# B times x with three real products, a root on GpSimd, and a new order of the row pipeline

**Profiler page.** One profiled execution on the slowest core, in us unless ns is written; L12 is line 12 of the kernel. 1 busy time (PEld: TensorE's weight loads), 2 busy tenths in 40 slices (PEclk: granted clock), 3 DMA queues, 4 the chain that ended last, 5 costly groups with the idle time before them and its releaser, 6 DMA issues. The chain is left out here.

```text
span 7333.7 us, 114417 instructions
## 1 busy us (share of the span) xinstructions
PE 6098.2 (83%) x32270; PEld 4401.6 (60%) x32270; DVE 6611.3 (90%) x14567; ACT 5929.9 (81%) x12025; POOL 2421.9 (33%) x1669
## 2 busy tenths in 40 slices
PE   6888878878878878788878878878888689999997
PEld 4555555555555555555555555555555478888886
DVE  8999999999999999999999999999999856666664
ACT  7889988988989889989888888989899655555553
POOL 2444444444444434444444434444444300000000
PEclk9999988999989989988999988989999899999998
DMA  6777877777778777877877877777777668888886
GB/s 130 169 168 165 168 159 166 167 162 168 165 162 167 165 160 165 168 159 168 167 161 168 168 159 167 165 162 166 167 167 167 142 147 201 203 202 202 201 202 136
DMA packets 1067145, 1232.54 MB, mean 168 GB/s; under 512 B 86608, under 2 KB 902736, under 8 KB 1033808
## 3 DMA queue, kind: packets, MB, share of 16 engines
q0 software_dynamic: 165888, 671.16, 49.3%
q1 hardware_dynamic: 900688, 554.81, 28.7%
HBM read 284.13 MB, written 270.53 MB: 76 GB/s over the span
## 5 line engine op out<-in xcount | busy, mean ns | idle before, releaser
L280 PE MATMUL ps_add<-prod_a,ident 128*128 128x512 f32 x2048 | 1246.0, 694 | 1036.9 <-DVE prod_b L705 1007.4
L280 PEld LDWEIGHTS ps_add<-prod_a,ident 128*128 128x128 f32 x2048 | 386.9, 222 | 1344.2 <-issue 1246.5
L280 PE MATMUL ps_add<-prod_b,ident 128*128 128x512 f32 x2048 | 1165.5, 653 | 0.0
L1201 ACT ACTIVATE y_t<-ps_z,vec 128x256 f32<-128x256 f32 x1056 | 499.3, 473 | 456.9 <-PE ps_z L1135 456.9
L280 PEld LDWEIGHTS ps_add<-prod_b,ident 128*128 128x128 f32 x2048 | 440.3, 215 | 595.2 <-issue 595.2
L1278 DVE TENSOR_TENSOR out_half<-x_block,ps_out 128x512 f32<-128x512 f32 x512 | 351.1, 687 | 484.4 <-PE ps_out L1103 476.6
L477 POOL TENSOR_TENSOR forget_prod<-forget 128x1024 f32<-128x1024 f32 x128 | 340.2, 2658 | 926.6 <-ACT forget L577 926.6
L1107 PE MATMUL ps_z<-ln_t,ws_t 128*128 128x256 f32 x2112 | 628.0, 379 | 1.4 <-ACT ln_t L1180 1.4
L1135 PE MATMUL ps_z<-y_t,v_t 128*128 128x256 f32 x2104 | 627.5, 380 | 0.0
L449 POOL DMA_DIRECT2D x_row<-prod_a x128 | 109.8, 858 | 1490.7 <-DVE prod_a L717 1460.3
L1265 DVE TENSOR_SCALAR ln_block<-x_block,norm 128x128 f32<-128x128 f32 x2112 | 578.1, 341 | 14.7 <-DMA x_block<-x_dram 13.8
(11 more groups left out here) (232 smaller groups left out, 18175.1 us busy)
## 6 DMA issues: line engine op xcount, KB each, us to landing
x_block<-x_dram SPq DMA_DIRECT2D x264, 512.0 KB, 5.8
x_row<-in_x_dram SPq DMA_DIRECT2D x256, 512.0 KB, 6.5
soft<-soft_relu POOLq DMA_DIRECT2D x128, 1024.0 KB, 10.1
x_row<-prod_a POOLq DMA_DIRECT2D x256, 512.0 KB, 6.0
x_row<-inp_vec POOLq DMA_DIRECT2D x256, 512.0 KB, 5.4
x_dram<-x_row SPq DMA_DIRECT2D x128, 1024.0 KB, 3.9
out_dram<-out_half SPq DMA_DIRECT2D x1024, 128.0 KB, 3.1
forget_sum<-forget POOLq DMA_DIRECT2D x128, 512.0 KB, 4.6
```

Source lines behind the costliest of these rows:

```text
L280: last = nc.tensor.matmul(psA[bank][:, :, :], ident[:, :], four(t, g), start=t is terms[0], stop=t is terms[-1])
L1201: nc.scalar.activation(Y[slot % 2][:, chunks(g), t, :], psZ[g][t % 2][:, 0:HALF].rearrange("p (j b) -> p j b", b=NB), ACT.Sigmoid, bias=ve ...
```

**Starting point.**

| what | us |
| --- | --- |
| median of 3 runs (7335.76 to 7336.29) | 7336.1 |
| the profiled execution, its own time | 7335.53 |
| its span in the trace | 7333.7 |
| VectorE (DVE) busy | 6611.3 (90%) |
| TensorE (PE) busy | 6098.2 (83%) |
| ScalarE (ACT) busy | 5929.9 (81%) |
| GpSimd (POOL) busy | 2421.9 (33%) |

**Reference program.**

```python
xn = _ln_c(x)                       # layer norm over the 128 channels
forget_gate = sigmoid(xn @ Wf + bf + 2.0)
input_gate  = sigmoid(xn @ Wi + bi)
delta       = softplus(xn @ Wd + bd) * 0.1
Br, Bi, Ar, Ai = ...                # spectra of the taps, one value per (row, column, channel); A is scaled by its magnitude
Bx_r = Br * x_r - Bi * x_i          # x_r, x_i: the two 64-channel halves of xn
Bx_i = Br * x_i + Bi * x_r
inp  = delta * input_gate * Bx      # each half
# 16 times: h = forget_gate * (A h, complex) + inp
x = x + h
# then layer norm, a matrix, batch norm, and a recurrence over all 16384 positions; x = x + that
```

**Patch.** Bx is computed with three real products: Br (x_r + x_i), and a product of each half of xn with a combined coefficient, which is added to it. TensorE makes x_r + x_i by two matmuls with the identity (`add_split`), and its final sum reads the shared product once for each half (`add_shared`). The two combined coefficients are made once in the taps. The root for the first layer norm, before by Ln, Exp and Square on ScalarE and a Newton step on VectorE, is a power on GpSimd. The order of the work within a row is new on all engines; two of the operations move to another step of the pipeline.

```diff
+                def add_split(bank, h, buf):
+                    for k in range(2):
+                        last = nc.tensor.matmul(psA[bank][:, :, :].rearrange("p a b -> p (a b)"), ident[:, :],
+                                                halves(buf, h)[:, :, k * H:(k + 1) * H], start=k == 0, stop=k == 1)
+                    return last
+                def add_shared(bank, g, own, shared):
+                    out = psA[bank][:, :, :]
+                    nc.tensor.matmul(out, ident[:, :], four(own, g), start=True, stop=False)
+                    return nc.tensor.matmul(out.rearrange("p b (k c) -> p b k c", k=2), ident[:, :],
+                                            four(shared, g)[:, :, 0:H].unsqueeze(2).broadcast_to([P, 4, 2, H]), start=False, stop=True)
...
# TensorE, row (the four sums of Bx, and the two new ones)
-                        add_up(0, 3, PAS[(m - 2) % 2], PBuf).then_inc(bx_sums_2, 1)
-                        add_up(1, 2, PAS[(m - 2) % 2], PBuf).then_inc(bx_sums_2, 1)
-                        add_up(0, 0, PAS[(m - 1) % 2], PBuf).then_inc(bx_sums_1, 1)
-                        add_up(1, 1, PAS[(m - 1) % 2], PBuf).then_inc(bx_sums_1, 1)
+                        add_shared(1, 2, PAS[(m - 2) % 2], PBuf)
+                        add_shared(0, 3, PAS[(m - 2) % 2], PBuf).then_inc(bx_sums3, 1)
+                        add_split(1, 0, XN).then_inc(x_sums0, 1)
+                        add_split(0, 1, XN).then_inc(x_sums1, 1)
+                        add_shared(0, 0, PAS[(m - 1) % 2], PBuf).then_inc(bx_sums_1, 1)
+                        add_shared(1, 1, PAS[(m - 1) % 2], PBuf).then_inc(bx_sums_1, 1)
...
# GpSimd, row
+                        TT(rstd1[:, :], moment[0][5][:, :], minus_half[:, :], ALU.pow).then_inc(root1_ready, 1)
...
# ScalarE, row
-                        nc.scalar.activation(log_var[:, :], moment[0][5][:, :], ACT.Ln).then_inc(log_done, 1)
-                        nc.scalar.activation(guess[:, :], log_var[:, :], ACT.Exp, scale=-0.5).then_inc(guess_done, 1)
-                        nc.scalar.activation(guess_var_sq[:, :], guess[:, :], ACT.Square)
...
# VectorE, setup and row
+                V.tensor_tensor(taps_sb[:, 3 * H:4 * H], taps_sb[:, 3 * H:4 * H], taps_sb[:, 2 * H:3 * H], ALU.subtract)
+                V.tensor_tensor(taps_sb[:, 4 * H:5 * H], taps_sb[:, 4 * H:5 * H], taps_sb[:, 2 * H:3 * H], ALU.subtract)
...
-                        TT(full(PBuf, 0), crossed(XN, 0), cf2(coef[(m - 2) % 2], 5, False), M).then_inc(b_cross, 1)
-                        TT(full(PBuf, 1), crossed(XN, 1), cf2(coef[(m - 2) % 2], 5, False), M).then_inc(b_cross, 1)
-                        TT(full(PAS[(m - 1) % 2], 1), full(XN, 1), cf2(coef[(m - 1) % 2], 4, True), M)
-                        TT(full(PAS[(m - 1) % 2], 0), full(XN, 0), cf2(coef[(m - 1) % 2], 4, True), M)
-                        STT(newton[:, :], moment[0][5][:, :], -0.5, guess_var_sq[:, :], M, M)
-                        STT(rstd1[:, :], newton[:, :], 1.5, guess[:, :], A, M).then_inc(rstd1_ready, 1)
+                        TT(halves(PBuf, 0)[:, :, 0:H], psA[1][:, :, :].rearrange("p a b -> p (a b)").rearrange("p (b c) -> p b c", c=H),
+                           coef[(m - 2) % 2][:, 4, :].unsqueeze(1).broadcast_to([P, HB, H]), M).then_inc(b_cross, 1)
+                        TT(full(PAS[(m - 2) % 2], 1), crossed(XN, 1), cf2(coef[(m - 2) % 2], 5, False), M)
+                        TT(halves(PBuf, 1)[:, :, 0:H], psA[0][:, :, :].rearrange("p a b -> p (a b)").rearrange("p (b c) -> p b c", c=H),
+                           coef[(m - 2) % 2][:, 4, :].unsqueeze(1).broadcast_to([P, HB, H]), M).then_inc(b_cross, 1)
+                        TT(full(PAS[(m - 1) % 2], 0), crossed(XN, 0), cf2(coef[(m - 1) % 2], 5, False), M)
```

More of the change, by code:

```diff
@@ L174, in metaformer @@
             x_loaded = sem("x_loaded")
[L175 removed]
+            x_sums0 = sem("x_sums0")
+            x_sums1 = sem("x_sums1")
+            xn0 = sem("xn0")
+            xn_1 = sem("xn_1")
             xn_turned0 = sem("xn_turned0")
             xn_turned_1 = sem("xn_turned_1")
[L178 removed]
+            xnt0 = sem("xnt0")
+            xnt_ready_1 = sem("xnt_ready_1")
             SETUP_STEPS, SETUP_LOADS = 4, 5
@@ L290, in row @@
                 def row(r, m):
-                    if on(r - 2):
-                        bank_free(ADD_READERS, 2, 0, r)
-                        pe.wait_ge(b_cross, 2 * (r - 2) + 2)
-                        add_up(0, 3, PAS[(m - 2) % 2], PBuf).then_inc(bx_sums_2, 1)
                     if on(r - 1):
+                        bank_free(GATE_READERS, 4, 0, r)
+                        pe.wait_ge(xnt0, r)
+                        for b in range(4):
+                            last = nc.tensor.matmul(psG[:, 0, b * C:(b + 1) * C], XNT[:, 0 + b, :], wg[:, 2 * C:3 * C], start=True, stop=True)
+                        last
                         bank_free(TURN_READERS, 1, 0, r)
@@ new lines, in row @@
+                    if on(r - 1):
+                        bank_free(GATE_READERS, 4, 3, r)
+                        pe.wait_ge(xnt_ready_1, 3 * (r - 1) + 2)
+                        for b in range(4):
+                            last = nc.tensor.matmul(psG[:, 3, b * C:(b + 1) * C], XNT[:, 8 + b, :], wg[:, 2 * C:3 * C], start=True, stop=True)
+                        last
+                        bank_free(GATE_READERS, 4, 4, r)
+                        for b in range(4):
+                            last = nc.tensor.matmul(psG[:, 0, b * C:(b + 1) * C], XNT[:, 4 + b, :], wg[:, 0 * C:1 * C], start=True, stop=True)
+                        last.then_inc(gate_sums, 1)
+                        bank_free(GATE_READERS, 4, 5, r)
+                        for b in range(4):
+                            last = nc.tensor.matmul(psG[:, 1, b * C:(b + 1) * C], XNT[:, 8 + b, :], wg[:, 0 * C:1 * C], start=True, stop=True)
+                        last
@@ L322, in row @@
                     if on(r - 2):
-                        bank_free(ADD_READERS, 2, 2, r)
+                        bank_free(ADD_READERS, 2, 3, r)
                         pe.wait_ge(a_cross, r - 1)
[L325 to L331, removed]
+                        add_up(1, 1, PAS[(m - 2) % 2], PBuf).then_inc(ah_sums, 1)
                     if on(r):
@@ L336, in row @@
                     if on(r - 1):
-                        bank_free(GATE_READERS, 4, 3, r)
+                        bank_free(GATE_READERS, 4, 6, r)
+                        pe.wait_ge(xnt_ready_1, 3 * (r - 1) + 3)
                         for b in range(4):
[L339 to L359, removed]
+                            last = nc.tensor.matmul(psG[:, 2, b * C:(b + 1) * C], XNT[:, 12 + b, :], wg[:, 0 * C:1 * C], start=True, stop=True)
+                        last.then_inc(gate_sums, 1)
                     if on(r - 4):
@@ L367, in row @@
                         bank_free(ADD_READERS, 2, 4, r)
-                        pe.wait_ge(a_straight, r - 1)
-                        add_up(0, 3, PAS[(m - 2) % 2], PBuf).then_inc(ah_sums, 1)
+                        add_up(0, 0, PAS[(m - 2) % 2], PBuf).then_inc(ah_sums, 1)
+                    if on(r - 1):
+                        bank_free(GATE_READERS, 4, 7, r)
+                        for b in range(4):
+                            last = nc.tensor.matmul(psG[:, 3, b * C:(b + 1) * C], XNT[:, 12 + b, :], wg[:, 2 * C:3 * C], start=True, stop=True)
+                        last.then_inc(gate_sums, 1)
                     if on(r - 4):
@@ new lines, in row @@
+                        bank_free(ADD_READERS, 2, 5, r)
+                        add_split(1, 0, XN).then_inc(x_sums0, 1)
+                        bank_free(GATE_READERS, 4, 9, r)
+                        for b in range(4):
+                            last = nc.tensor.matmul(psG[:, 1, b * C:(b + 1) * C], XNT[:, 0 + b, :], wg[:, 1 * C:2 * C], start=True, stop=True)
+                        last.then_inc(gate_sums, 1)
+                        bank_free(GATE_READERS, 4, 10, r)
+                        for b in range(4):
+                            last = nc.tensor.matmul(psG[:, 2, b * C:(b + 1) * C], XNT[:, 4 + b, :], wg[:, 1 * C:2 * C], start=True, stop=True)
@@ new lines, in row @@
+                        last.then_inc(gate_sums, 1)
+                    if on(r - 2):
+                        bank_free(ADD_READERS, 2, 6, r)
+                        pe.wait_ge(a_straight, r - 1)
+                        add_up(0, 2, PAS[(m - 2) % 2], PBuf).then_inc(ah_sums, 1)
+                        bank_free(ADD_READERS, 2, 7, r)
+                        add_up(1, 3, PAS[(m - 2) % 2], PBuf).then_inc(ah_sums, 1)
+                    if on(r - 1):
+                        bank_free(GATE_READERS, 4, 11, r)
+                        for b in range(4):
+                            last = nc.tensor.matmul(psG[:, 3, b * C:(b + 1) * C], XNT[:, 12 + b, :], wg[:, 1 * C:2 * C], start=True, stop=True)
+                        last.then_inc(gate_sums, 1)
```

(144 more changed lines are left out.)

360 lines of the change are left out of this document (128 added, 232 removed).

**Predicted.** The prediction took VectorE to bound the first stage. From 7336 us it took off 174 us for VectorE's saved work, giving 7162, and added some 23 us for new waits: 7185 us, range 7115 to 7290 us.

**Outcome.** New time over old: 1.0068, so slower.

The changed kernel takes 7385.1 us (median of 3 runs, 7381.4 to 7391.5) against 7336.1 us: a ratio of 1.0068, 95% interval 1.0054 to 1.0083. It is slower by 49 us; 151 us less had been forecast.

The account below looks back on a forecast made before the run.

Parts of the forecast that it names:

- VectorE bounds the first stage, and two products halved and a root gone save 1.36 us a row: First stage, VectorE busy 980 us of a millisecond: products save 1.06 us a row, root 0.3; 174 us over 128 rows.
- What leaves VectorE shortens the row, as long as no other engine fills up: First stage, row of about 45 us: VectorE idles under 1 us of it, so work taken off it shortens the row.
- 0.2 us a row for new waits on VectorE: First stage: allowance for waits the new order leaves on VectorE, from closer ties with TensorE; some 23 us in all.
- TensorE's added sums are the strongest way to a slower kernel: First stage: sums obstruct VectorE, 2 us of new waits a row against 1.36 saved, 82 us more, 7418; chance of slower 0.13.
- they fit into TensorE's idle time: First stage: two more sums of four matmuls, at most 5.6 us a row, fit into the 8.5 us TensorE idles.

**Why the prediction was wrong.**

The main cause of the outcome is the new place of one transfer. GpSimd issues the DMAs that add one buffer to another; its new order issues the addition into forget_sum (512 KB) directly behind the one into soft (1024 KB), and so both are under way when x is loaded. The load lands 9.0 us after its issue where it took 6.3, and VectorE waits 1.8 to 1.95 us a row for it, in a stage of 128 rows. With that issue alone moved back ahead of soft's the changed kernel took 7170.0 us, 215 us less than it had; with it alone moved behind soft's the kernel before took 7438.0 us, 104 us more, and got the same wait, 1.1 us a row. Of the 49 us by which the changed kernel is slower, some 22 arise in this first stage, where the wait took more than VectorE had saved; the other 27 lie at the end of the program, and their cause stays open.

- *VectorE bounds the first stage, and two products halved and a root gone save 1.36 us a row.* Right in its terms: a product out of PSUM took 0.60 us from start to start instead of 1.14 for the full one, and the two small instructions of the root, 0.17 us each, are gone. VectorE's busy time a row fell from 0.980 x 44.84 = 43.9 us to 0.945 x 44.99 = 42.5 us, by 1.4. That this is so close to the forecast is in part luck, since 0.5 us of it come from another product that the forecast did not have (see the last section). It is luck too that the kernel with the transfer moved back came out 164 us under the one before, where the saving had been put at 174: its first stage was 194 us shorter, and its end, which was not in the sum, 25 us longer.
- *What leaves VectorE shortens the row, as long as no other engine fills up.* This is the step that failed. I looked for the limit among the engines' busy shares; the DMA engines, at 0.78 in the mean, were not looked at, nor what a new order of issues does to the one load that VectorE waits for. They are full in the stretch in which x is loaded, before the change (1.00 to 1.12 in three windows of 4 us) and after it (1.02 to 1.16 in four); the added 512 KB make that stretch longer, and the load lands 2.7 us later. The whole diff moves the issue of forget_sum behind soft's, and the prediction passed over it.
- *0.2 us a row for new waits on VectorE.* Mis-sized: idle time a row rose from 0.9 us (20 us of a millisecond) to 2.5 us (55 us of one), by 1.6, and the wait for the load of x alone is 1.8. (Over 128 rows 0.2 us are 25.6 us; the sum took 23.)
- *TensorE's added sums are the strongest way to a slower kernel.* The wrong rival. VectorE waited for TensorE's sums 1.4 us in a millisecond, and with half of the added matmuls left out the kernel took 7376.1 us against 7385.1, with runs that overlap. That they fit into TensorE's idle time was right.
- *The end of the program* was not in the sum at all. Of the 49.6 us between the two spans 22.2 stand before the second stage's first matmul (5883.9 against 5906.1 us), and the first to last start of that line takes 1389.6 us before and 1389.3 after. The rest, 27 us, lies behind VectorE's last instruction: 44.3 us pass from there to the end of the span before, 71.4 after. From the last stores on, the trace shows only small transfers there. The DMA view of that stretch, before and after (packets, MB, share):

```profile
q14 instruction: 21, 0.17, 1.3%
```

```profile
q14 instruction: 52, 0.43, 2.3%
```

The loading of instructions grew there, from 21 packets to 52, but that it makes the end longer is not shown. The kernel that loaded the first half of x sooner had 37 packets and an end of 70.4 us; the one with the later statistics and GpSimd's two products cut short, which has the rest of the change too, was back at 21 packets and 45.0 us. No run took it apart, so why the end is longer stays open. The kernel with the transfer moved back has this longer end (69.7 us) too: its second stage starts 193.6 us sooner than that of the kernel before (5690.3 against 5883.9), of which 164 are left at the end.

The page "DMA: Bandwidth & Descriptors" of the Trainium skill says in its section "Issuing engines are not separate DMA queues" that transfers from all issuing engines run on the same 16 DMA engines and interleave. The traces agree: a load issued by SyncE landed 2.7 us later when a transfer issued by GpSimd stood beside it.

**What to carry to other kernels.**

When a new order moves the issue of a transfer, list what else is in flight there, and look whether a load that the busiest engine waits for is among it; a mean DMA share of 0.78 can hide stretches that are full. An expected gain that does not come is looked for first in the waits of the engine that was to gain: here one line of that list named the load, and moving the issue of another transfer won back 215 us. To issue half of the load some 3 us sooner did not help here, where the DMA engines were full; to take 512 KB out of its way did.

**What the runs showed of the hardware that was not expected.**

With the statistics of x later in VectorE's order, a VectorE product with both inputs in SBUF met two GpSimd products and took 4.77 us on the mean instead of 1.22, and ended 1.1 us after GpSimd's second one in the row shown; with GpSimd's products cut to a sixteenth it took 1.22. Beside the same two products the statistics (one input) kept their 0.28 us each in the changed kernel. The kernel before paid a little of this: one of its products started 0.6 us before GpSimd was done, and took 1.75 us on the mean. From 1000 to 5000 us, before:

```profile
L740 DVE TENSOR_TENSOR prod_a<-inp_vec,coef 128x1024 f32<-128x1024 f32 x88 | 154.4, 1754 | 0.0
```

In the changed kernel that product (L809) takes 1.23 us, so 0.5 us a row of VectorE's busy time went away by the new order, unforeseen; together with the 1.36 us forecast that is more than the 1.4 us measured, and the difference was not traced. With forget_sum's transfer moved back, a small instruction with two inputs in SBUF meets GpSimd instead, the first of the moments of x: in the row shown it started 0.5 us before GpSimd's second product was done (at 2542.56) and took 0.55 us, where it took 0.19 in the changed kernel.

```profile
2542.07 0.55 DVE L714 TENSOR_TENSOR mean_dif<-stats_x 128x16 f32<-128x16 f32 x1
```

The page "SBUF — State Buffer" of the Trainium skill states in "Who interferes with whom" that a VectorE instruction with two SBUF inputs contends with a GpSimd instruction that reads SBUF, and that one with at most one SBUF input, outside the two-port modes, does not. The traces agree on both counts, by the 4.77 us and the 0.28 us above.
